# A graph layer on one core: ranks by scans, records stored column by column, x loaded at once, attention output added before a tile ends

## The edit

Ranks: a running count of each tile's edges along the columns of a window (`seen`) comes from 25 scans on VectorE; two matmuls a half window (`ones_b` on `seen`, `below_b` on `mask`) give the rank, marked with a large number where the mask is set, so that a max over the tiles picks it, straight from PSUM. Two more matmuls a window do the same for the spill offsets. Records: `fields` has the column outermost and the tile innermost, so the matmul's moving operand is contiguous, and the VectorE product that writes it reads `mask` across columns. x is loaded in two parts up front, all its moments are taken before the windows, and its transposes are planned from before the first window on. The zeros of `extra` are written after the last store of `table`. Attention: from tile 6 on its output is added to x ahead of the tile's last block, and the graph sum is added straight into `x2`, without `base`; the projections are planned every 3 blocks instead of 4.

```diff
-    for g in range(NT // GROUP):
-        at.append((20 * g + 5, 0, "ln", g, 0))
-        for i in range(GROUP):
-            at.append((20 * g + 15 + 4 * i, 5, "xturn", g * GROUP + i, 0))
-            at.append((20 * g + 18 + 4 * i, 6, "gee", g * GROUP + i, 0))
+    for t in range(NT):
+        at.append((-30 + 4.5 * t, 5, "xturn", t, 0))
+        at.append((-27 + 4.5 * t, 6, "gee", t, 0))
...
-QKV_AT, QKV_STEP = 4, 4
+QKV_AT, QKV_STEP = 3, 3
...
-        r = pair_at(p)
-        at.append((r - 5, 1, "basein", p, 0))
+        end = p * PER_PAIR + blocks_of(p)
+        if waits(2 * p):
+            end = max(QKV_END + 2 + 11 * (p + 1), end + 10)
+            at.append((end - 9, 1, "basein", p, 0))
+        for b in range(n):
             t = 2 * p + b
+            r = end - 10 + 5 * b if waits(t) else C * (t + 1) - 8
...
-        pos = max(end + 34, pos)
+        pos = max(end + 28, pos)
...
 # sync: loads of x
+            load_x(0, LN_SPLIT, 0)
...
+            load_x(LN_SPLIT, NT, 1)
...
 # tensor: ranks
-                    pe.matmul(to, above_b[:, :], mask[:, :, lo:lo + n], start=True, stop=not half, skip_group_check=True)
+                    pe.matmul(to, ones_b[:, :], seen[:, :, lo:lo + n], start=True, stop=False)
+                    m = pe.matmul(to, below_b[:, :], mask[:, :, lo:lo + n], start=False, stop=True)
                     if half:
-                        pe.matmul(to, ones_b[:, :], in_first[:, w, :].unsqueeze(2).to_broadcast([P, NT, n]), start=False, stop=True,
-                                  skip_group_check=True)
-                    for j in range(n - 1):
-                        m = pe.matmul(to[:, :, j + 1:n], ones_b[:, :], mask[:, :, lo + j:lo + j + 1].to_broadcast([P, NT, n - 1 - j]),
-                                      start=False, stop=True, skip_group_check=True)
+                        pe.matmul(spot_p, big_b[:, :], mask[:, :, lo + n - SPILL:lo + n], start=True, stop=False)
+                        m = pe.matmul(spot_p, ident_b[:, :], spill_b[:, w, :].unsqueeze(2).to_broadcast([P, NT, SPILL]), start=False, stop=True)
...
 # tensor: records
-                        pe.matmul(place_p[w % 2].rearrange("p (f t) -> p f t", f=FIELDS), hot_lane[:, w % 2, :, j], fields[:, w % 2, :, :, j],
+                        pe.matmul(place_p[w % 2].rearrange("p (f t) -> p f t", f=FIELDS), hot_lane[:, w % 2, :, j], fields[:, w % 2, j, :, :],
...
 # vector: ahead of the windows
-                dve.tensor_reduce(in_first[:, :, :], cols[:, :, :, 0:COLS - LATE], AX.X, ALU.add)
-                dve.tensor_reduce(in_last[:, :, :], cols[:, :, :, COLS - LATE:COLS], AX.X, ALU.add).then_inc(mask_set, 1)
+            moments(LN_SPLIT, NT, 1)
+                for t in range(NT):
+                    m = dve.tensor_tensor_scan(seen[:, t, :], first_not[:, :], mask[:, t, 0:J], 0.0, ALU.mult, ALU.add)
...
 # vector: ranks
-                    s(dve.tensor_tensor(now, mask[:, :, lo:hi], prefix_p(w, half), ALU.mult))
+                    m = dve.tensor_reduce(rank_f[:, lo:lo + n], prefix_p(w, half).rearrange("p t j -> p j t"), AX.X, ALU.max)
+                    if half:
+                        m = dve.tensor_reduce(spot_f[:, :], spot_p.rearrange("p t j -> p j t"), AX.X, ALU.max)
...
 # vector: records
-                    dve.tensor_tensor(fields[:, w % 2, :, :, 0:n], mask[:, :, lo:lo + n].unsqueeze(1).to_broadcast([P, FIELDS, NT, n]),
-                                      vals[:, :, lo:lo + n].unsqueeze(2).to_broadcast([P, FIELDS, NT, n]), ALU.mult).then_inc(field_set, 1)
+                    dve.tensor_tensor(fields[:, w % 2, :, :, :],
+                                      mask[:, :, lo:lo + n].rearrange("p t j -> p j t").unsqueeze(2).to_broadcast([P, n, FIELDS, NT]),
+                                      vals[:, :, lo:lo + n].rearrange("p f j -> p j f").unsqueeze(3).to_broadcast([P, n, FIELDS, NT]),
+                                      ALU.mult).then_inc(field_set, 1)
...
 # vector: "keep", tiles from 6 on
+                        dve.scalar_tensor_tensor(x2[0:T, p % 2, b, :], extra_in[0:T, t % 2, :], 0.0, x_keep[0:T, t % 3, :], ALU.max, ALU.add)\
+                            .then_inc(x2_set[p % 2], 1)
...
 # vector: "mix", tiles from 6 on
+                        dve.wait_ge(mix_mm, t + 1)
+                        dve.tensor_tensor(x_keep[0:T, t % 3, :], mix_p[0:T, :], x_keep[0:T, t % 3, :], ALU.add).then_inc(mix_taken, 1)
```

More of the change, by code:

```diff
@@ L34 @@
 SPILL = 8
-GROUP = 5
+LN_SPLIT = 5
+WAIT_PAIRS = 3
+BIG = 65536.0
 FIELDS = 6
@@ L58 @@
 assert J == NW * COLS and J == FULL + 1 and P // 2 <= LAST
-assert NT % GROUP == 0 and NT * T == N and N + P <= ROOM
+assert NT * T == N and N + P <= ROOM
 def tiles_of(p):
@@ L107, in front, with waits @@
         at.append((10 * w + 15, 4, "place", w, 0))
-    for g in range(NT // GROUP):
-        at.append((20 * g + 5, 0, "ln", g, 0))
-        for i in range(GROUP):
-            at.append((20 * g + 15 + 4 * i, 5, "xturn", g * GROUP + i, 0))
-            at.append((20 * g + 18 + 4 * i, 6, "gee", g * GROUP + i, 0))
+    for t in range(NT):
+        at.append((-30 + 4.5 * t, 5, "xturn", t, 0))
+        at.append((-27 + 4.5 * t, 6, "gee", t, 0))
     return [(name, i, j) for _, _, name, i, j in sorted(at)]
-QKV_AT, QKV_STEP = 4, 4
-PAIR_AT = QKV_AT + QKV_STEP * NT + 8
-PAIR_STEP = 14
+QKV_AT, QKV_STEP = 3, 3
+QKV_END = QKV_AT + QKV_STEP * NT + 3
 SLOT_STEP = 6
-def pair_at(p):
-    return max(PAIR_AT + PAIR_STEP * p, p * PER_PAIR + blocks_of(p) + 7)
+ATTEND = (("ask", 0), ("bend", 2), ("mix", 4))
+ROUTE = (("x2", 0), ("norm", 1), ("turn", 5), ("logits", 7), ("rank", 10.5), ("start", 12.5), ("send", 13.5), ("table", 14.5), ("landed", 20))
+def waits(t):
+    return t < 2 * WAIT_PAIRS
 def stages():
@@ L137, in stages @@
         at.append((QKV_AT + QKV_STEP * (t + 1) + 1, 2, "kvadd", t, 0))
-    end = QKV_AT + QKV_STEP * NT + 3
-    at.append((end, 0, "kvs", 0, 0))
-    at.append((end, 1, "w1in", 0, 0))
+    at.append((QKV_END, 0, "kvs", 0, 0))
+    at.append((QKV_END, 1, "w1in", 0, 0))
     for i in range(NE):
-        at.append((20 + 8 * i, 7, "split", i, 1))
-        at.append((end + 14 + 2 * i, 7, "split", i, 0))
+        at.append((20 + 6 * i, 7, "split", i, 1))
+        at.append((QKV_END + 14 + 2 * i, 7, "split", i, 0))
     for p in range(PAIRS):
+        n = tiles_of(p)
         for i in range(parts_of(p)):
             at.append((p * PER_PAIR + i * PART - 4, 0, "hot", p, i))
-        r = pair_at(p)
-        at.append((r - 5, 1, "basein", p, 0))
-        for b in range(tiles_of(p)):
-            t = 2 * p + b
[L151 to L156, removed]
+        end = p * PER_PAIR + blocks_of(p)
[3 more added lines that the diff above has]
+        for b in range(n):
+            t = 2 * p + b
+            r = end - 10 + 5 * b if waits(t) else C * (t + 1) - 8
+            at.append((r - 6, 1, "qin", t, 0))
+            for name, d in ATTEND:
+                at.append((r + d, 1, name, t, 0))
+        for name, d in ROUTE:
             at.append((end + d, 1, name, p, 0))
         lo, hi = full_slots(p - 1), full_slots(p)
-        pos = max(end + 34, pos)
+        pos = max(end + 28, pos)
         for i, k in enumerate(range(lo, hi + 1)):
@@ L171, in stages @@
                 at.append((pos + 5, 7, "turn_hidden", k, 0))
-                at.append((max(pos - 14, end + 22), 8, "fetch", k, 0))
+                at.append((max(pos - 12, end + 20.5), 8, "fetch", k, 0))
             pos += SLOT_STEP
-    for e in range(NE):
-        at.append((pair_at(1) + 34 + 2 * e, 2, "spare", e, 0))
+        if p == 1:
+            for e in range(NE):
+                at.append((end + 16 + 2 * e, 2, "spare", e, 0))
     return [(name, i, j) for _, _, name, i, j in sorted(at)]
@@ L278, in build @@
             wg_s = sb("wg_s", [P, KD, D], F32, placing)
[L279 to L282, removed]
+            x_in = sb("x_in", [P, NT, D], F32, placing)
+            stat1 = sb("stat1", [P, NT, 6], F32, placing)
+            mv1 = sb("mv1", [P, NT, 2], F32, placing)
+            rs1 = sb("rs1", [P, 4, NT], F32, placing)
             g_out = sb("g_out", [P, 2, D], F32, placing)
             bias_in = sb("bias_in", [P // 4 + NE, BIAS], F32, placing)
-            zeros = sb("zeros", [P, 1600], F32, placing)
+            zeros = sb("zeros", [P, 800], F32, placing)
             src_i = sb("src_i", [P, J], I32, placing)
@@ L290, in build @@
             tile_b = sb("tile_b", [P, J], BF16, placing)
-            vals = sb("vals", [P, FIELDS, J], BF16, placing)
-            above_b = sb("above_b", [P, P], BF16, placing)
+            vals = sb("vals", [P, FIELDS, J + 1], BF16, placing)
             ones_b = sb("ones_b", [P, P], BF16, placing)
-            mask = sb("mask", [P, NT, J], BF16, placing)
-            in_first = sb("in_first", [P, NW, NT], BF16, placing)
-            in_last = sb("in_last", [P, NW, NT], BF16, placing)
+            ident_b = sb("ident_b", [P, P], BF16, placing)
```

(146 more changed lines are left out.)

60 lines of the change are left out of this document (24 added, 36 removed).

## What the kernel has to compute

```python
xn = _layernorm(x, axis=-1)
# graph part: relu(segment_sum(edge_val * xn[edge_col], edge_row) @ weight)
# mix part: linear attention over all nodes, 8 heads, feature map elu + 1
x = x + _L0_gnn_ref(xn, src, dst, edge_weight, L0_gnn_weight) + _L0_mix_ref(xn[None], ...)[0]
# ffn part: layer norm, top 2 of 8 experts, 256 -> 512 -> 256, exact gelu
x = x + _L0_ffn_ref(_layernorm(x, axis=-1)[None], ...)[0]
```

## Where the time went without the edit

| | |
|---|---|
| median of 3 runs | 1243.07 us (1239.48 to 1245.73) |
| profiled execution, own time | 1244.94 us |
| its span | 1242.9 us |
| TensorE matmul busy | 986.9 us (79%) |
| VectorE busy | 659.3 us (53%) |
| ScalarE busy | 234.3 us (19%) |
| GpSimd busy | 621.6 us (50%) |
| DMA moved | 125.48 MB |
| granted TensorE clock, mean | 0.81 of full |

### Profiler output for the unedited kernel

The page is one execution under the profiler, slowest core; times in us unless marked ns, Lnnn a source line. Parts: engine busy times, 40 slices in busy tenths (PEclk is TensorE's granted clock), DMA queues, the critical chain, the costliest instruction groups (busy, mean ns, idle before and its releaser), DMA issues.

```text
span 1242.9 us, 15540 instructions
## 1 busy us (share of the span) xinstructions
PE 986.9 (79%) x4623; PEld 729.4 (59%) x4623; DVE 659.3 (53%) x1817; ACT 234.3 (19%) x550; POOL 621.6 (50%) x571
## 2 busy tenths in 40 slices
PE   0786999996889887766697868887886888677996
PEld 0454565653778764555465656655654666465774
DVE  8856465576457556765454545554364536353221
ACT  0121111000234322100021212211121212122442
POOL 0000000000777777576477777776777777532332
PEclk9677667666899987675697979888898979877998
DMA  4013110000855567343344444453545454423332
GB/s 126 5 38 120 35 41 21 13 1 14 263 137 132 132 190 232 101 124 109 88 126 122 128 123 123 120 138 97 127 126 139 116 135 116 117 43 81 52 52 35
DMA packets 85706, 125.48 MB, mean 101 GB/s; under 512 B 16733, under 2 KB 67162, under 8 KB 85626
## 3 DMA queue, kind: packets, MB, share of 16 engines
q0 software_dynamic: 36064, 72.86, 24.6%
q1 hardware_dynamic: 46730, 49.59, 13.3%
q10 hardware_dynamic: 2832, 2.03, 0.8%
HBM read 93.40 MB, written 30.98 MB: 100 GB/s over the span
## 4 chain that ended last, share of the span: by engine, by line
PE 48%; DMA 18%; DVE 14%; issue 10%; POOL 7%; ACT 1%; SPq 1%; POOLq 0%; DVEq 0%; ACTq 0%
PE bank L886 11%; DMA rows<-table,slot_col 10%; PE bank L842 6%; POOL rows L686 4%; DMA out<-y,x_blk 4%; PE bank L899 3%; PE bank L831 2%; PE bank L845 2%; PE bank L866 2%; DMA table<-g_out 2%; PE bank L987 2%; PE bank L1008 2%; POOL out L705 1%; PE bank L896 1%; PE bank L988 1%
## 5 line engine op out<-in xcount | busy, mean ns | idle before, releaser
L686 POOL DMA_INDIRECT rows<-table,slot_col x450 | 465.2, 1034 | 442.4 <-DVEq L1151 303.9
L886 PE MATMUL bank<-rows,onehot 128*125 128x256 f32 x900 | 298.9, 443 | 117.0 <-DMA rows<-table,slot_col 116.3
L886 PEld LDWEIGHTS bank<-rows,onehot 128*125 128x125 f32 x900 | 174.1, 217 | 166.8 <-DMA rows<-table,slot_col 98.7
L705 POOL DMA_INDIRECT out<-y,x_blk x56 | 90.7, 1620 | 115.0 <-DMA out<-y,x_blk 49.9
L842 PE MATMUL bank<-fields,hot_lane 128*128 128x150 bf16 x391 | 107.6, 446 | 4.1 <-DVE fields L1118 4.1
L695 POOL DMA_INDIRECT routed<-z,to_row x50 | 63.2, 1264 | 58.8 <-issue 56.6
L1344 DVE TENSOR_TENSOR h_l<-bank,h_h 128x512 fp32r<-128x512 f32 x56 | 38.6, 689 | 94.8 <-ACT h_h L803 94.1
L842 PEld LDWEIGHTS bank<-fields,hot_lane 128*128 128x128 bf16 x391 | 55.5, 144 | 49.2 <-issue 4.5
L1008 PE MATMUL bank<-w2h,h_h 128*128 x224 | 75.1, 335 | 0.0
L1166 DVE TENSOR_TENSOR onehot<-lane_row,slot_row 128x750 f32<-128x750 f32 x75 | 70.0, 933 | 5.8 <-PE bank L886 4.4
L1168 DVE TENSOR_TENSOR onehot<-onehot,slot_w 128x750 f32<-128x750 f32 x75 | 70.6, 941 | 2.6
(11 more groups left out here) (233 smaller groups left out, 1673.6 us busy)
## 6 DMA issues: line engine op xcount, KB each, us to landing
x_blk<-routed SPq DMA_DIRECT2D x56, 129.0 KB, 2.6
rows<-table,slot_col POOLq DMA_INDIRECT x450, 3.4
w2l<-in_L_ffn_W SPq DMA_DIRECT2D x8, 512.0 KB, 11.6
w1l<-in_L_ffn_W SPq DMA_DIRECT2D x8, 512.0 KB, 11.2
x_in<-in_x SPq DMA_DIRECT2D x5, 625.0 KB
table<-g_out SPq DMA_DIRECT2D x25, 125.0 KB
extra<-zeros SPq DMA_DIRECT2D x4, 781.2 KB
x_keep<-in_x SPq DMA_DIRECT2D x25, 125.0 KB
```

The lines of the kernel that those rows point to most:

```text
L686: pool.indirect_dma_start(rows[:, x_ % RING, :], None, table, bass.IndirectOffsetOnAxis(ap=slot_col[:, x_ // C, x_ % C:x_ % C + 1], axis=0))\
L705: pool.indirect_dma_start(out, bass.IndirectOffsetOnAxis(ap=x_blk[:, k % XBUF, D + 1:ROW].bitcast(I32), axis=0), y[:, k % YBUF, :], None, ...
L886: pe.matmul(agg[t % 2][0:T, :], onehot[:, (i * parts_of(0) + part) % 2, x_ % PER_PAIR % PART, :], rows[:, x_ % RING, :], start=c == 0, sto ...
```

## On the chip

Run time went up by 1.3%.

The changed kernel takes 1258.67 us (median of 4 runs, 1252.66 to 1263.7) against 1241.71 us of the kernel before (median of 4). The ratio is 1.0131, with a 95% interval of 1.007 to 1.0192: slower by 17 us. The profiled execution has a span of 1260.6 us.

The account below looks back on a forecast made before the run. The prediction took TensorE to bound the front stage before the change and VectorE after it. From 1243 us it took 37 for the front stage and 20 at the end, giving 1186 us, range 1130 to 1218 (8 in 10).

Parts of the forecast that it names:

- the second term: Behind the front stage: pairs routed some 17 blocks earlier, about four of 22 end scatters move ahead, some 20 us less.
- The warning: Slower, about 1255 us, if record matmuls stayed at 8.3 us and packed attention steps held up the blocks; slower 0.05.
- The first term: Front stage: ends near 262 us instead of 299, 37 us less, with windows of about 12 us after 55 us.

## Review

### Why the prediction was wrong

The forecast was 1186 us, 37 us less in the front stage and 20 us less behind it, with a chance of 5 in 100 that the kernel would be slower. It takes 1258.7 us instead of 1241.7.

**The cause of the outcome.** The change moved, in GpSimd's order, the scatters that send a pair's rows to the experts from 19 to 13.5 blocks behind the point where the pair's x2 is ready. GpSimd also issues the gathers that feed the block sums, and runs ahead of TensorE with them, by up to 12 (`RING`). In one of the steady pairs of the changed kernel, taken as an example, it was 5 ahead when it came to the scatters. TensorE was then 9 blocks behind x2, and the ranks, from which the scatters' addresses come, stand 10.5 behind x2 in its order. GpSimd then waits, and issues no gathers meanwhile: 128.4 us in total before these scatters against 58.8 us in the kernel before. TensorE in turn waits for rows. With the scatters put back to 19 blocks, and the fetches one block later, the changed kernel took 1196.6 us, 62 us less, with 59.3 us of such waits. With the scatters at 13.5 in the kernel before and nothing else changed, that kernel went from 1241.7 to 1308.7 us. With them at 16 in the changed kernel it took 1229.7 us. The Trainium skill says on the page PSUM — Partial Sum Buffer, section Engine vs sequencer instructions, that the queue of GpSimd is strictly first in, first out. The trace agrees: no gather passes a scatter that waits; at 838.44 us, for instance, GpSimd is idle for 7.03 us with gathers behind the scatter in its order.

**The step that failed** is the second term, that each pair is routed some 17 blocks earlier and that this brings some 20 us at the end. It took the plan's positions as a pure gain, put the cost in the block stage at nothing, and did not ask what each engine stands in front of when it comes to a step. The distance of the scatters, 19 to 13.5, was in the plan of the change and in no term of the sum. The kernel before had already shown the price: 58.8 us idle before these scatters, with waits of up to 14.6 us. The stages behind the front took 51 us more, not 20 us less.

The gain at the end did come: from the last gather to the end it was 165.6 us and is 135.5, 30 us less. But from the first gather to the last it was 770 us and is 852, 82 us more, and for that the sum had no term. With the scatters back at 19 this stage takes 784 us and the end 140. Beside the new front with the whole old plan (770 and 163 us, 1209.6 in all) that is 15 us more in the block stage and 23 less at the end, and the time is 1196.6 us, so the rest of the new plan is worth 13 us.

**The warning named the wrong way to lose.** It had record matmuls that stay slow and attention steps that hold up the blocks. The record matmuls became twice as fast, 31 in 4.1 us instead of 8.3. With the attention put back behind each pair's last block, and every tile by way of `base`, the kernel took 1260.2 us, and a steady pair of tiles 67.5 us instead of 67.8. With the projections every 4 blocks again, and one more pair by way of `base`, it took 1265.1 us; the stall only moved.

**The first term was right in sum, by luck.** The front stage hands over 34 us earlier, against 37 forecast, and the new front with everything else as before took 1209.6 us, 33 us less than the 1243.0 beside it. VectorE became its bound, as forecast. But two errors cancelled. A window took 10.5 us, not 12: the fields product across columns costs 6.28 us, or 1.8 ns an element (it was 2.03 us, 0.6 ns an element, with both inputs along the columns), not 7.3. And the windows began at 84 us, not 55. The work ahead of them had taken 36 us in the kernel before, not 30, VectorE stood still for 22.8 us for the load of x, whose larger part of 20 tiles landed at 42.3 us, and the 25 scans took 21.6 us in the chain, not 15; the moments of x, for which some 13 us are left, took less than the 20 forecast. The load of x up front, ahead of everything that the windows need, is thus part of the chain, where five smaller loads were spread over the stage before.

The Trainium skill, page Vector Engine (DVE) Microarchitecture Reference, section Measured stream behaviour on trn2, has a 4-byte program at 1.05 ns a column with contiguous operands and at 1.73 to 1.98 ns where a source, or all three operands, hop with each element. The 1.8 ns of this bf16 product with a hopping source are within that. The 0.6 ns of the same product along the columns are below the contiguous figure, so here the change of layout cost threefold.

### What to carry to other kernels

Where one engine both feeds the critical stage and waits for a side chain, the place of each waiting step in its order is a cost of its own. The distance must be counted from where that engine is, its run-ahead taken off, and not from where the consumer is. In the pair looked at here, 13.5 blocks less a run-ahead of 5 left 8.5, and the ranks needed 10.5. Each block of distance was worth 11 us, while the rest of the replanning gained 13 us in all. The idle time before the step in the trace of the kernel before, 58.8 us, had shown that there was no slack to give away. If a chain of steps is moved earlier as a whole, an engine that has other work behind its step in the chain has to be looked at by itself.

### What the runs showed of the hardware

- Matmuls of 150 bf16 columns with a moving operand that steps over 23 elements between columns ran every 266 ns (8 in 2.13 us of the kernel before), with a contiguous one every 133 ns (23 in 3.07 us of the changed kernel). The granted clock was 0.50 of full in both stretches, the level of 1.2 GHz, so the clock is not the difference. The weights were laid out alike. In a stretch with a granted clock of 0.78 the stepping ones ran every 267 ns (23 in 6.15 us), no faster.
- A scan on VectorE over 391 bf16 columns took 21.59 / 25 = 0.86 us, 2.2 ns an element, where the plain reduce over 4675 bf16 elements in the kernel before took 1.08 ns each (5027 ns in all).
- A max over the tiles read straight from PSUM, across columns, took 471 ns for 300 elements; the sum over the product in SBUF, with as many elements, had taken 690 ns. The operation and the place of the source both differ, so the runs do not say which of them made it faster.
